# Attention state accumulated in one PSUM bank in 64-feature blocks, with the pattern split spread over nine steps

### Which function is being tuned?

```python
h = _layernorm(x, axis=-1) * (1 + ca) + sa
# attention without softmax: 16 heads of 16 features, causal mask
q, k, v = _rope(split(silu(h @ Wq))), _rope(split(silu(h @ Wk))), split(h @ Wv)
energy = jnp.einsum('bhnd,bhmd->bhnm', q, k) * mask
out = jnp.einsum('bhnm,bhmd->bhnd', energy, v)
gate = jax.nn.sigmoid(h @ Wg1 @ Wg2)
x = x + ga * (layernorm(out * gate) @ Wo)
h = _layernorm(x, axis=-1) * (1 + cb) + sb
# feed-forward: mean over the tokens of gelu(h @ input_patterns.T), top_k,
# then two more selections, and one row per batch element added to every token
x = x + gb * _L0_ffn_ref(h, ...)
```

### What does the change do?

The state products of a tile are now two calls, one per chunk of 64 tokens. Each makes four matmuls of 64 by 64 features, two per block of 128 features, one into the upper and one into the lower 64 partitions, and they add to what the bank ps_f[0] holds. After each chunk VectorE writes state_bd as the product of the bank and the diagonal mask; the running state in SBUF and GpSimd's masking are gone. The first chunk's copy stands where the addition stood, the second's after the statistics of the gated output of the next step. Because ps_f[0] holds the state until the last tile, feed-forward groups 0 and 1 both use ps_f[1], and each group is computed one slot later. The pattern split runs over steps 4 to 12, and a group of the first half waits only for its own pieces. The gate of the feed-forward part is spread in step 11 through ps_s[0].

```diff
--- before.py
+++ after.py
@@ -58,7 +58,7 @@
 ROUNDS = 32 // DIGIT
 HALF = 16
-PAT_STEPS = range(4, 10)
+PAT_STEPS = range(4, 13)
 X_PIECES = (1, 2, 4)
 HALF_ROUNDS = HALF // DIGIT
@@ -203,7 +203,6 @@
         qT = place("qT", [P, 3, KT, P])
         keo = place("keo", [P, KT, 2, 2, CH])
         q_bd = place("q_bd", [P, KT, 2, 2, CH])
-        state = place("state", [P, 2, 2, KT, P])
         state_bd = place("state_bd", [P, 3, 2, KT, P])
         z_hi = place("z_hi", [P, KT, P], F32R)
         z_lo = place("z_lo", [P, KT, P], F32R)
...
@@ -429,11 +427,17 @@
         def group_of(step, g):
-            n = GROUPS * (step - FFN_LAG) + g
-            if step < FFN_LAG or n >= B * JIN * 2:
+            n = GROUPS * (step - FFN_LAG) + g - 1
+            if step < FFN_LAG or not 0 <= n < B * JIN * 2:
                 return None
             return n // (JIN * 2), n % JIN, n // JIN % 2, n
+        def group_bank(n):
+            return ps_f[1] if n < 2 else ps_f[n % 2]
         def turned(written):
@@ -444,6 +448,11 @@
             i, n = step - PAT_STEPS[0], len(PAT_STEPS)
             return slice(NIN * i // n, NIN * (i + 1) // n)
+        def pat_pieces_of(j):
+            return -(-(j + 1) * P * len(PAT_STEPS) // NIN)
         SEL = [(JIN, NIN, KIN), (JPROC, NPROC, KPROC), (JOUT, NOUT, KOUT)]
...
@@ -576,18 +586,6 @@
-                t = tiles(step, 3)
-                if t is not None:
-                    pool.wait_ge(state_ready, t + 1)
-                    if t == 0:
-                        pool.wait_ge(sel_in, 16)
-                    wait(pool, out_ps, t - 1)
-                    pool.tensor_tensor(state_bd[:, t % 3].rearrange("p s k n -> p (s k) n"),
-                                       state[:, t % 2].rearrange("p s k n -> p (s k) n"),
-                                       diag.unsqueeze(1).broadcast_to((P, 2 * KT, P)), ALU.mult).then_inc(bd_ready, 1)
                 if step == 4:
                     pool.wait_ge(wo_hi_ready, 1)
                     pool.tensor_tensor(wo_lo[:], wo_ga[:], wo_hi[:].bitcast(F32), ALU.subtract).then_inc(wo_ready, 1)
...
@@ -794,9 +792,13 @@
                 for k in range(KT):
                     last = pe.transpose(ps_f[1][:, k * P:(k + 1) * P], mod_rows[:, k * P:(k + 1) * P], ident)
                 last.then_inc(modT_ps, 1)
-                mm(ps_f[0][:, 0:E], selrows[0:B, :], gate_rows[0:B, :]).then_inc(gates_ps, 1)
-                pe.wait_ge(gates_ps, 1)
-                mm(ps_f[0][:, E:2 * E], spread[96:96 + B, :], gate_rows[96:96 + B, :]).then_inc(gates_ps, 1)
+                mm(ps_f[1][:, E:2 * E], selrows[0:B, :], gate_rows[0:B, :]).then_inc(gates_ps, 1)
+            def spread_last_gate():
+                pe.wait_ge(blocks_ready[0], NT)
+                mm(ps_s[0][:, 0:E], spread[96:96 + B, :], gate_rows[96:96 + B, :]).then_inc(gates_ps, 1)
             def ffn(step, g):
                 at = group_of(step, g)
@@ -805,23 +807,22 @@
                 b, j, half, n = at
+                if n < JIN:
+                    pe.wait_ge(pat_ready[0], pat_pieces_of(j))
+                    pe.wait_ge(pat_ready[1], pat_pieces_of(j))
                 if n == 0:
-                    pe.wait_ge(pat_ready[0], len(PAT_STEPS))
-                    pe.wait_ge(pat_ready[1], len(PAT_STEPS))
-                    pe.wait_ge(wo_ga_ready, 1)
-                    pe.wait_ge(gb_ready, 1)
-                    pe.wait_ge(mod_ready, 4)
-                if n == 1:
                     pe.wait_ge(zT_ready, FFN_LAG - 4)
                     pe.wait_ge(h3T_ready, FFN_LAG - 5)
+                if n == 2:
+                    pe.wait_ge(bd_ready[0], NT)
                 if n % JIN == 0:
                     pe.wait_ge(h3_lo_ready, n // JIN * (TPB // 2) + TPB // 2)
-                wait(pe, gelu_done, n - 1)
+                wait(pe, gelu_done, n if n == 1 else n - 1)
                 rows = slice(j * P, (j + 1) * P)
                 toks = slice(half * FREE, (half + 1) * FREE)
                 terms = [(w, a, k) for k in range(KT) for w, a in ((pat_hi, h3_hi), (pat_hi, h3_lo), (pat_lo, h3_hi))]
                 for i, (w, a, k) in enumerate(terms):
-                    last = mm(ps_f[n % 2][:, :], w[:, k, rows], a[:, k, toks], i == 0, i == len(terms) - 1)
+                    last = mm(group_bank(n)[:, :], w[:, k, rows], a[:, k, toks], i == 0, i == len(terms) - 1)
                 last.then_inc(f_ps, 1)
             def turn(src, n_tiles, into=ps_t):
@@ -862,13 +863,18 @@
                             if k == KT - 1 and s == 1:
                                 last.then_inc(pair_ps[g], 1)
-            def state_products(t):
-                for s, rows in enumerate((slice(0, CH), slice(0, P))):
-                    for k in range(KT):
-                        last = mm(ps_o[:, (s * KT + k) * P:(s * KT + k + 1) * P],
-                                  qk_rot[rows, t % 3, E + k * P:E + (k + 1) * P], v_sb[rows, t % 4, k * P:(k + 1) * P])
-                last.then_inc(kv_ps, 1)
+            def state_products(t, chunk):
+                rows = slice(chunk * CH, (chunk + 1) * CH)
+                for k in range(KT):
+                    for h in range(2):
+                        at = slice(k * P + h * CH, k * P + (h + 1) * CH)
+                        last = mm(ps_f[0][h * CH:(h + 1) * CH, k * CH:(k + 1) * CH],
+                                  qk_rot[rows, t % 3, E + at.start:E + at.stop], v_sb[rows, t % 4, at],
+                                  t == 0 and chunk == 0 and k == 0, True)
+                last.then_inc(state_ps[chunk], 1)
             def qk_terms(t, first_term, end):
                 for i in range(first_term, end):
@@ -901,18 +907,20 @@
                 if step == 4:
                     spread_gates()
+                if step == FFN_LAG + 1:
+                    spread_last_gate()
                 ffn(step, 0)
                 t = tiles(step, 4)
                 if t is not None:
-                    pe.wait_ge(bd_ready, t + 1)
+                    pe.wait_ge(bd_ready[0], t + 1)
+                    wait(pe, bd_ready[1], t)
                     pe.wait_ge(blocks_ready[0], t + 1)
                     pe.wait_ge(blocks_ready[1], t + 1)
                     pe.wait_ge(v_ready, t + 1)
                     wait(pe, og_ready, t)
-                    wait(pe, state_ready, done(step - 1, 3))
                     wait(pe, x1_ready, done(step - 1, 5))
                     attention_out(t, 0)
                     attention_out(t, 1).then_inc(out_ps, 1)
...
@@ -967,10 +974,10 @@
                 if t is not None:
                     pe.wait_ge(rot_ready, t + 1)
                     pe.wait_ge(v_ready, t + 1)
-                    wait(pe, state_ready, t)
-                    wait(pe, og_ready, done(step, 4))
-                    wait(pe, x1_ready, done(step, 5))
-                    state_products(t)
+                    if t == 0:
+                        pe.wait_ge(mod_rows_ready, 2)
+                    wait(pe, bd_ready[1], t)
+                    state_products(t, 0)
                 t = tiles(step, 3)
@@ -992,11 +999,18 @@
                     pe.wait_ge(z_ready, t + 1)
                     if t == 0:
                         pe.wait_ge(mod_ready, 4)
+                        pe.wait_ge(wo_ga_ready, 1)
                     wait(pe, zT_ready, t)
                     wait(pe, h3T_ready, done(step, 6))
                     if step >= FFN_LAG:
                         pe.wait_ge(rot_ready, NT)
                     turn(z[:, t % 2, :], KT, into=turned(step)[:, E:2 * E]).then_inc(zT_ps, 1)
+                t = tiles(step, 3)
+                if t is not None and t < NT - 1:
+                    pe.wait_ge(bd_ready[0], t + 1)
+                    state_products(t, 1)
                 t = tiles(step, 5)
@@ -1174,6 +1188,18 @@
                 dve.tensor_tensor(blocks[:, t % 2, i], ps_s[i][:, :].rearrange("p (q n) -> p q n", n=CH),
                                   tril.unsqueeze(1).broadcast_to((P, 4 * KT, CH)), ALU.mult).then_inc(blocks_ready[i], 1)
+            def carry(t, chunk):
+                dve.wait_ge(state_ps[chunk], t + 1)
+                wait(dve, out_ps, t - 2 + chunk)
+                summed = ps_f[0][:, 0:KT * CH].rearrange("p (k x n) -> p k x n", k=KT, x=1)
+                dve.tensor_tensor(state_bd[:, t % 3, chunk].rearrange("p k (h n) -> p k h n", h=2),
+                                  summed.broadcast_to((P, KT, 2, CH)),
+                                  diag.rearrange("p (x h n) -> p x h n", x=1, h=2).broadcast_to((P, KT, 2, CH)),
+                                  ALU.mult).then_inc(bd_ready[chunk], 1)
             for step in range(1, NT + 6):
                 t = tiles(step, 5)
...
@@ -1228,6 +1254,8 @@
                 if t is not None:
                     dve.wait_ge(og_ready, t + 1)
                     partial_moments(1, og[:, t % 2, :], t)
+                    if t < NT - 1:
+                        carry(t, 1)
                 t = tiles(step, 1)
```

(34 more changed lines are left out.)

### Where does the old version spend its time?

One profiled execution on the slowest core, in us unless ns is written; L12 is line 12 of the kernel. 1 busy time (PEld: TensorE's weight loads), 2 busy tenths in 40 slices (PEclk: granted clock), 3 DMA queues, 4 the chain that ended last, 5 costly groups with the idle time before them and its releaser, 6 DMA issues.

```text
span 195.2 us, 4391 instructions; the slowest of 8 cores (190.8 to 195.2 us)
## 1 busy us (share of the span) xinstructions
PE 165.8 (85%) x1642; PEld 118.7 (61%) x1642; DVE 111.9 (57%) x394; ACT 87.2 (45%) x245; POOL 53.6 (27%) x85
## 2 busy tenths in 40 slices
PE   0239799699989898999999999999699998888791
PEld 0114578587878787888887878888444434333451
DVE  2147695969898989885434130800276208736753
ACT  3061785846968677678444654545400003200000
POOL 5011344574757676661413140000000000000000
PEclk9999999969999999999999999999957999979998
DMA  5999910000000000000000002999999970000003
GB/s 82 260 272 290 309 71 5 2 3 0 3 0 2 5 0 5 0 3 0 0 3 0 0 0 59 268 333 304 368 304 338 301 247 4 0 2 3 0 3 107
DMA packets 10740, 19.31 MB, mean 99 GB/s; under 512 B 1200, under 2 KB 7776, under 8 KB 10336
## 3 DMA queue, kind: packets, MB, share of 16 engines
q1 hardware_dynamic: 10368, 18.79, 31.1%
q10 hardware_dynamic: 352, 0.25, 0.6%
HBM read 18.51 MB, written 0.52 MB: 98 GB/s over the span
## 4 chain that ended last, share of the span: by engine, by line
PE 66%; DVE 16%; issue 7%; DMA 5%; POOL 2%; ACT 2%; SPq 1%; DVEq 0%
PE ps_f L763 28%; PE ps_o L763 13%; PE ps_qk L763 6%; PE ps_s L763 6%; DMA w_raw<-wk 5%; PE ps_v L763 4%; DVE reached L1427 3%; PE ps_t L830 3%; PE ps_t L763 2%; DVE xh L1137 2%; DVE stats L1124 1%; PE ps_f L830 1%; DVE flags L1451 1%; POOL rstd L514 1%; DVE state L1348 1%
## 5 line engine op out<-in xcount | busy, mean ns | idle before, releaser
L617 ACT ACTIVATE ps_f<-ps_f 128x512 f32<-128x512 f32 x32 | 18.7, 586 | 22.5 <-PE ps_f L763 22.5
L763 PE MATMUL ps_f<-h_hi,pat_hi 128*128 128x512 f32 x64 | 25.6, 401 | 0.0
L763 PE MATMUL ps_f<-h_hi,pat_lo 128*128 128x512 f32 x64 | 25.0, 391 | 0.0
L763 PE MATMUL ps_f<-h_lo,pat_hi 128*128 128x512 f32 x64 | 25.0, 390 | 0.0
L763 PEld LDWEIGHTS ps_f<-reached,ones_b 128*128 128x128 bf16 x320 | 10.1, 98 | 18.5 <-DVE reached L1427 16.3
L514 POOL TENSOR_TENSOR rstd<-var_eps,nhalf 128x1 f32<-128x1 f32 x24 | 14.0, 591 | 26.2 <-DVE var_eps L1132 26.2
L763 PE MATMUL ps_t<-filler,ones_b 128*128 128x512 bf16 x59 | 19.6, 416 | 0.5 <-ACT oa L755 0.3
L763 PE MATMUL ps_f<-reached,ones_b 128*128 128x15 bf16 x320 | 12.3, 172 | 5.7 <-DVE reached L1427 5.3
L763 PEld LDWEIGHTS ps_f<-h_hi,pat_lo 128*128 128x128 f32 x64 | 12.0, 188 | 2.6
L763 PEld LDWEIGHTS ps_f<-h_hi,pat_hi 128*128 128x128 f32 x64 | 12.0, 188 | 2.4
L763 PEld LDWEIGHTS ps_f<-h_lo,pat_hi 128*128 128x128 f32 x64 | 12.0, 188 | 2.2
(11 more groups left out here) (211 smaller groups left out, 375.3 us busy)
## 6 DMA issues: line engine op xcount, KB each, us to landing
wp_sb<-wp_t SPq DMA_DIRECT2D x2, 4096.0 KB, 24.1
pat_raw<-pat_t SPq DMA_DIRECT2D x1, 2048.0 KB, 10.0
outpat_sb<-outpat SPq DMA_DIRECT2D x1, 2048.0 KB, 16.7
wmod_sb<-wmod SPq DMA_DIRECT2D x1, 1024.0 KB, 9.8
wout_sb<-wout_t SPq DMA_DIRECT2D x1, 1024.0 KB, 15.9
wmod_sb<-wmod SPq DMA_DIRECT2D x1, 512.0 KB, 6.9
x_all<-x SPq DMA_DIRECT2D x1, 512.0 KB, 10.0
pv_sb<-pv SPq DMA_DIRECT2D x1, 512.0 KB, 13.0
```

What stands on the lines that cost most here:

```text
L617: act.activation(ps_f[n % 2][:, :], ps_f[n % 2][:, :], ACT.Gelu, accum_out=acc[:, b, j, half:half + 1]).then_inc(gelu_done, 1)
L763: return pe.matmul(out_ap, lhsT, rhs, start=start, stop=stop, skip_group_check=True)
```

### How fast was the old version?

| | before |
|---|---|
| time, median of 3 runs | 200.0 us (198.56 to 200.19) |
| the profiled execution: its time, and its span on the slowest core | 197.09 us, 195.2 us |
| busy in the span: TensorE, VectorE, ScalarE, GpSimd | 165.8, 111.9, 87.2, 53.6 us |
| TensorE busy in 45 to 60, 60 to 70, 70 to 80 us | 14.01 of 15, 9.33 and 9.27 of 10 us |
| TensorE busy in each 10 us from 80 to 130 us | 10.00, 10.00, 9.85, 9.80, 10.00 us |
| VectorE busy in 45 to 60, 60 to 70, 70 to 80 us | 13.77 of 15, 9.46 and 9.03 of 10 us |
| VectorE busy in 80 to 90, 90 to 100, 100 to 110 us | 8.10, 4.12, 3.74 us |
| state products on TensorE, one tile | 1.28 us |
| Gelu of one feed-forward group on ScalarE | 0.586 us, and 0.203 us to read the sum |
| copy of q (qT) on ScalarE | 0.401 us |
| tile steps in the chain: starts of the attention outputs | 38.16, 48.64, 58.03, 67.41, 76.83, 86.61, 99.60 us |

### What happened to the run time?

The kernel now needs 1.8% more time.

The changed kernel is slower. It took 202.95 us (median of 4 runs, 201.52 to 205.21) where the kernel before took 199.43 us (198.56 to 200.19, 4 runs beside it); the ratio is 1.0177, with a 95% interval of 1.0111 to 1.0243. The four runs spread widely, and the lower two alone (201.52 and 202.25 us) would put it only 1.2% above. In a second series it was 1.0200 (1.0150 to 1.0250) times the kernel before, 200.35 against 196.35 us, which confirms the loss.

What follows compares the result with a forecast made beforehand. VectorE was taken to bound the 9.38 us tile steps, TensorE everything from 80 us on. Gains of 3.6 us against a 3.4 us wait gave net -0.2 us: 199.6 us, within 197.0 and 202.3.

Steps and rivals of the forecast that it cites:

- The wait: Feed-forward group 1 waits for group 0's Gelu, behind ScalarE's copies and table load; TensorE stands still about 3.4 us.
- the net 0.2: Whole kernel: gains of 3.6 us against TensorE's wait of about 3.4 us, net -0.2 us.
- The tile steps: Steps before the feed-forward groups, where VectorE closes the loop: about 0.32 us shorter each, 1.6 us over five.
- the smaller state copy: VectorE's tile-step loop: half-width masked copy replaces the 682 ns state update, saving 0.26 us; second copy returns 0.08 us.
- z's disturbance: Tile steps: a GpSimd piece that ends sooner disturbs the normalisation of z less, perhaps 0.5 us in all.
- Sum of the gains: Shorter tile steps, less disturbance of z, step 4's gate copy and fewer last-tile state products: 3.6 us in all.
- the gate copy that left step 4: Step 4 loses the gate copy too, 0.7 us with the rest.
- The last tile's missing state products: On TensorE the last tile has half the state products, a gain of 0.8 us.
- The strongest other way: First Gelu's table load and copies overlap other work, steps shrink 0.8 us each: 196 us; faster by over 1%: 0.31.

### Why was the prediction wrong?

The prediction said 199.6 us, no change, and a range up to 202.3; measured were 202.95 us and a ratio of 1.0177. The main cause of the outcome is a wait with a second price. Feed-forward groups 0 and 1 share a bank and come one slot later, so the Gelu of group 0 stands behind five copies and a table load on ScalarE, and TensorE idles 3.20 us for it. Around the end of that wait TensorE's clock falls to half, 1.2 instead of 2.4 GHz, on six of eight cores. With that wait removed and all else of the change kept, the kernel took 194.74 us, 0.9863 of the kernel before; with the wait kept and filled with matmuls that do nothing it took 197.15 us, 1.0047; left as it is, 1.0200. On a time of about 196.4 us that is 1.84% or 3.6 us for the wait, 1.53% or 3.0 us for the clock, and 1.37% or 2.7 us gained by the rest. The forecast had 3.4 us, nothing and 3.6 us for these. The first kernel ran in another series than the other two, and by the medians its gain is 1.0% or 2.0 us and the wait 2.8 us, so these two parts are known to some 0.7 us only. The shared bank and later slots put alone into the kernel before made it 1.0288 times as long.

- **The wait, forecast at 3.4 us: right in mechanism and size, in part by chance.** The forecast added the copies of q and k (2.3 us), the table load (1.3) and the Gelu (0.8), less 0.8 us that hides them. These terms give 3.6 and not 3.4 us, and 200.0 less the net 0.2 would be 199.8 and not 199.6 us. The five copies overlap and took 1.84 us (85.69 to 87.53), so TensorE's idle time was 3.20 us. From the seventh attention output to the eighth it took 16.36 us with the wait, on cores that kept the full clock, and 12.92 without it, so the wait cost 3.4 us. The Trainium skill, "ScalarE: Activation LUTs", section "What ACT_TABLE_LOAD costs", gives about 1283 ns for the load, and the trace agrees with 1.28 us. The 1380 ns drain that the section adds isn't seen here: the last copy ends at 87.53, the load starts at 87.55, and the Gelu starts at 88.85, 0.02 us after the load.

- **The clock: the step that failed, since it was missing.** The prediction counted the idle time once, as "TensorE stands still for about 3.4 us", and put nothing for the work behind it. But in the second trace of the changed kernel the granted clock was 0.50 there on six of eight cores, which made the same stretch 1.4 to 4.3 us longer, and the time of the kernel is that of the slowest core. The trace of before already held the pattern: all eight cores had a wait of 1.80 us ahead of the second attention output, on core 3 at 36.4 to 38.2 us, and there the window from 40 to 44 us then ran at 0.58. That step took 10.27 to 10.48 us on four cores and 9.05 or 9.06 on the four whose clock stayed full. The Trainium skill, "TensorE: Matmul & The Clock Gate", section "What's actually happening", says that a monitor sets the share of clock pulses by how busy the array has been of late. The runs agree with it: with the wait as long but filled with matmuls the clock stayed at 1.00 on all cores.

- **The tile steps, forecast at 0.32 us a step: right in size, wrong in its parts.** A step went from 9.38 to 9.08 us. The prediction gave most of it to the smaller state copy (0.26 less 0.08 us). With the six-step pattern split restored the step was 9.45 us, so the new state gave nothing. VectorE did save 0.27 us there, but it then waited 0.18 us for GpSimd's root ahead of the second normalisation, and TensorE started the attention output 0.32 us after the second mask instead of 0.21. The nine-step split gave it all, 0.12 us by VectorE's piece and 0.24 us by GpSimd's. The prediction had that second part as z's disturbance, "perhaps 0.5 us in all", about 0.1 us a step, and it is over twice that. It falls on the first normalisation xh, as z now begins before GpSimd's piece. The Trainium skill, "Trainium Architecture — The Big Picture", section "What this means for kernel authors", calls the port that VectorE and GpSimd share in SBUF an exclusive lock. The traces agree that the two hold each other up: beside GpSimd's pieces of 0.98 and 0.74 us the same normalisation took 0.91 and 0.67 us, and beside none, 0.37 us in the kernel before. Each time it ended only 0.15 us after the piece, less than the 0.37 us that it takes alone, so that it stood still for the whole piece isn't shown.

- **Sum of the gains, forecast at 3.6 us: too high.** From the first attention output to the sixth a core at the full clock took 46.54 us before and 44.68 after, 1.9 us where the shorter steps, the lesser disturbance and the gate copy that left step 4 had been put at 2.8. The last tile's missing state products, put at 0.8 us, were spent again, since the matmul that spreads the gate (0.62 us in the chain) moved into the same stretch: seventh to eighth output, 12.99 us before and 12.92 without the wait. And the slot shift was not priced. In the kernel before, group 0 (1.4 us) stood ahead of the seventh output and filled its wait for the masks; without it the step is only 0.62 us shorter (9.72 to 9.10), so moving the group cost 0.8 us. With the slots and the bank alone changed the step fell to 9.17 us, which is the same. That leaves 1.9 + 0.1 - 0.8 = 1.2 us on such a core. The rest of the 2.0 to 2.7 us is argued, not isolated: cores 2 to 5 had lost 1.2 to 1.4 us to the low clock in an early step of the kernel before, and none did in that step of the changed one.

- **The strongest other way, steps shorter by 0.8 us and a first Gelu that overlaps other work:** neither came. The steps were 0.3 us shorter, none of it by TensorE's shorter state products, and the Gelu was waited for.

### What carries over to other kernels?

An idle time of TensorE had two prices here, the wait and the half clock behind it, and the second fell on some cores and not on others, while the slowest core set the time; so price a new wait at its length plus the worst low-clock stretch that the trace shows. When two uses come to share a buffer, read what the other engine has in its queue ahead of the operation that frees it: moving one Gelu ahead of five copies, and one table load into idle time, brought the ratio from 1.0200 to 0.9863. And before a smaller operation is booked as a gain, look at who ends last after it; here a cut of 0.27 us only uncovered a wait for GpSimd and a later start on TensorE, and the shorter operations beside VectorE's normalisation paid instead.

### What did the hardware show?

- With the same idle time of 3.20 us the cores did not behave alike: of eight cores in the second trace of the changed kernel, two kept the full clock, five lost 1.4 to 1.5 us and one 4.3 us; in the first trace the cores that kept it were others. Even 1.80 us of idle time, with the table loaded early, was followed by the half clock on seven of eight cores. What decides it on one core isn't shown.
- When the clock fell differed too, with the same 3.20 us of idle time. On core 7 of the changed kernel it was at half from about 89.0 us, 0.6 us before TensorE resumed, and on core 1 only from about 90.7 us, 0.9 us after it had resumed at 89.83.
- Twelve useless matmuls of 512 columns, 3.01 us, kept the clock at 1.00 on all eight cores from 80 to 110 us and made the kernel 3.0 us faster.
- A granted clock of 0.81 on all cores, from about 130 us, came in the first trace of the changed kernel and not in the second, where the loss was the same 2%; so it is not needed for the loss. Both kernels took some 3 us more in the first series than in the second (199.43 and 202.95 against 196.35 and 200.35 us). Whether this clock is the reason isn't shown.
